# Routing stage of a graph layer with a mixture of experts: the f16 sums are added to the rows on VectorE from SBUF, and the TensorE products that carried them into PSUM are left out

## Chip, cores and metric

The kernel runs on one core of one Trainium2 chip. The metric is the device time of one execution in microseconds (us), taken as the median of several executions.

## What is computed

`x` has 50000 rows of 256 f32 values. First every edge adds a weighted, layer-normalised row in f16 to the row of its source; then a top-1 mixture of eight experts with a capacity works on the layer-normalised rows:

```python
H = layernorm(x).astype(float16)
agg = segment_sum(H[dst] * weight16[:, None], src, 50000)      # f16
x = x + agg.astype(float32)
h = layernorm(x)
logits = h @ gate_w + gate_b
idx = argmax(softmax(logits))
pos = cumsum(one_hot(idx))[...] - 1          # place of a token in its expert's queue
kept = pos < C
y = (relu(h @ w1[idx] + b1[idx]) @ w2[idx] + b2[idx]) * (prob * kept)
x = x + nan_to_num(y)
```

## The kernel before

Three stages run one behind the other, each in a block of its own that all five engines leave together. `edge_and_constants` gathers rows, normalises them, sums them per source row and adds the sums to `agg`, an f16 array in HBM. `route_tokens` is the stage of the change. `run_experts` takes the tokens of each expert in units and computes the two layers.

**The routing stage** works through the 50000 rows in S = 49 steps of 1024 rows (128 partitions, G = 8 rows on each). Rows live in rings: eight buffers of `x1` (f32), four of `at` (the f16 sums of 1024 rows). What each engine does in step s:

- **SP**, in `body`: it stores the finished rows of step s - 3 to `out` (line 537), loads the sums of step s into `at` (line 523) and the rows of step s into `x1` (line 531).
- **TensorE** (PE), in `body`: `aggregate(s + 2)` carries the sums of step s + 2 into PSUM, as eight products of a 128x128 f16 identity with 256 columns of `at` each (line 674), into `ps_A`. Then `turn` transposes the normalised rows `h`, 16 pieces of 128x128 in four quarters k = 0 to 3 (line 724), `gate` multiplies each quarter with the gate's weights, behind a product that brings in the bias (lines 706 and 710), and `rank` counts places in the queues for step s - 1 (lines 686 to 694). The order within a step is: aggregate, turn 0, turn 1, gate 0, turn 2, gate 1, turn 3, gate 2, rank, gate 3.
- **VectorE** (DVE), in `body`: `scales(s)` (lines 802 and 807), `add(s + 1)`, which adds `ps_A` to `x1` in one instruction of 128x2048 (line 781), `statistics(s + 1)` (lines 787 and 795), `choice(s - 1)`, the arg max of the logits (lines 817 to 832), and `slot(s - 2)`, each token's row in the queues (lines 847 to 864).
- **ScalarE** (ACT): it normalises the rows (line 636), takes the deviation of the next step behind the second quarter (line 607), and copies the transposed quarters to SBUF (line 646).
- **GpSimd** (POOL): for each step eight indirect DMAs that scatter the records of its tokens into `slots` (line 592), released by `slot_ready`.

The order is written out by hand: each engine runs its list in order and waits on semaphores. `agg_up` counts the steps whose sums stand in `ps_A`, `x1_ready` those that have been added. `ps_A` has one buffer, so `aggregate(s)` waits until `add(s - 1)` has read it. `choice(s)` waits for `gated` (the last product of gate 3 of step s), the first product of gate 0 waits for `hot_ready` of the step before and for ScalarE's first copy. VectorE and ScalarE run steps 8 to 47 as a loop whose body has eight steps, TensorE steps 8 to 39.

Of the kernel before, what the change touches and what calls it, by code (L numbers as in the profile page):

```python
# [383 lines left out]
def route_tokens(nc, ctx, t):  # L384
# [39 lines left out]
    BLANK = blank.shape[1] * P  # L424
    b1r = sb("b1r", [B1, P], F32)
    gb = sb("gb", [P, E], F32)
    ident16 = sb("ident16", [P, P], F16)
    stats = sb("t_stats", [P, G, 6], F32)
    std = sb("t_std", [P, 2, G], F32)
    shift = sb("t_shift", [P, 2, G], F32)  # L430
# [18 lines left out]
    slot_i = sb("slot_i", [P, RING, G], I32)  # L449
    ones, before, ident, eps = t["ones"], t["before"], t["ident"], t["eps"]  # L450

    ps_A = ctx.enter_context(nc.psum_tensor("ps_A", [P, G, D], F32))
    ps_T = ctx.enter_context(nc.psum_tensor("ps_T", [P, 2, 4, P], F32))
    ps_L = ctx.enter_context(nc.psum_tensor("ps_L", [P, 512], F32))
    ps_R = ctx.enter_context(nc.psum_tensor("ps_R", [P, 512], F32))
# [25 lines left out]
    vector_set = sem("t_vector_set")  # L481
    x_loaded = [sem(f"x_loaded{r}") for r in range(RING)]
    agg_loaded = [sem(f"agg_loaded{r}") for r in range(AGGS)]
    agg_up = sem("agg_up")
    x1_ready = sem("x1_ready")
    stats_ready = sem("t_stats_ready")
    std_ready = sem("t_std_ready")
# [20 lines left out]
    with nc.Block() as block:  # L508

        @block.sync  # L510
        def _(sp):
            sp.dma_start(gw[:], gate_w.rearrange("(k p) e -> p k e", p=P)).then_inc(consts, 16)
            sp.dma_start(gb[:], gate_b.partition_broadcast(P)).then_inc(consts, 16)
            sp.dma_start(b1r[:], b1.rearrange("e (k p) -> (e k) p", p=P)).then_inc(consts, 16)

            def load(i, r):
                s = RING * i + r
                b = base_of(i, r)

                if not (isinstance(i, int) and s < AGGS):  # L520
                    sp.wait_ge(agg_up, s + 1 - AGGS)
                    sp.nop(nofuse=True)
                sp.dma_start(at[:, r % AGGS], agg[bass.ds(b, STEP), :].rearrange("(p g) d -> p g d", g=G))\
                    .then_inc(agg_loaded[r % AGGS], 16)

                if not (isinstance(i, int) and i == 0):
                    sp.wait_ge(out_written[r], 16 * i)
                    sp.nop(nofuse=True)
                    sp.wait_ge(h_ready, BANKS * (s + 1 - RING))
                    sp.nop(nofuse=True)  # L530
                sp.dma_start(x1[:, r], x[bass.ds(b, STEP), :].rearrange("(p g) d -> p g d", g=G))\
                    .then_inc(x_loaded[r], 16)

            def store(i, r):
                sp.wait_ge(x1_ready, RING * i + r + 1)
                sp.nop(nofuse=True)
                sp.dma_start(out[bass.ds(base_of(i, r), STEP), :].rearrange("(p g) d -> p g d", g=G), x1[:, r])\
                    .then_inc(out_written[r], 16)

            def body(i, r):  # L540
                if not (isinstance(i, int) and RING * i + r < LEAD):
                    store(*before_of(i, r, LEAD))
                load(i, r)
            steps(sp, S, RING, body)
            n = S // RING
            for back in range(LEAD - 1, 0, -1):
                store(*before_of(n, 0, back))

            sp.wait_ge(out_written[RING - 1], 16 * n)
            store(n, 0)  # L550
            for r in range(RING):
                sp.wait_ge(out_written[r], 16 * (n + (r == 0)))

            sp.wait_ge(counts_ready, 1)
            sp.wait_ge(blank_set, 2)
            row = sp.value_load(first_blank[0:1, 0:1], min_val=0, max_val=E * QUEUE - BLANK)
            sp.dma_start(slots[bass.ds(row, BLANK), :].rearrange("(p s) w -> p s w", p=P), blank[:])\
                .then_inc(blanked_first, 16)
            sp.wait_ge(blanked_first, 16)
# [101 lines left out]
        @block.tensor  # L661
        def _(pe):
            pe.wait_ge(consts, 48)
            pe.transpose(ps_L[:, 0:B1], b1r[:], ident[0:B1, 0:B1]).then_inc(b1_turned, 1)
            pe.wait_ge(b1_ready, 1)

            def aggregate(i, r):
                s = RING * i + r
                pe.wait_ge(agg_loaded[r % AGGS], 16 * ((RING // AGGS) * i + r // AGGS + 1))

                if not (isinstance(i, int) and s == 0):
                    pe.wait_ge(x1_ready, s)
                for g in range(G):
                    last = pe.matmul(ps_A[:, g, :], ident16[:], at[:, r % AGGS, g, :], start=True, stop=True)
                last.then_inc(agg_up, 1)

            def rank(i, r):

                s = RING * i + r
                q = r % 2  # L680

                pe.wait_ge(hot_ready, s + 1)
                if not (isinstance(i, int) and s < 1):
                    pe.wait_ge(slot_ready, s)
                for g in range(G):
                    pe.matmul(ranks[:, 0:g + 1, :], before[:],
                              hot[:, q, g, :].unsqueeze(1).broadcast_to([P, g + 1, E]),
                              start=(g == 0), stop=False, skip_group_check=True)
                for g in range(G - 1):
                    pe.matmul(ranks[:, g + 1:G, :], upto[:],  # L690
                              hot[:, q, g, :].unsqueeze(1).broadcast_to([P, G - 1 - g, E]),
                              start=False, stop=False, skip_group_check=True)
                for g in range(G):
                    last = pe.matmul(ranks[:, G, :], ones[:], hot[:, q, g, :],
                                     start=False, stop=(g == G - 1), skip_group_check=True)
                last.then_inc(ranked, 1)

            def gate(i, r, k):
                s = RING * i + r
                q = r % 2  # L700
                pe.wait_ge(hT_ready, BANKS * s + k + 1)

                if k == 0:
                    if not (isinstance(i, int) and s < 1):
                        pe.wait_ge(hot_ready, s)
                    pe.matmul(logits, ident[:], gb[:].unsqueeze(1).broadcast_to([P, G, E]),
                              start=True, stop=False, skip_group_check=True)
                for g in range(k * G // BANKS, (k + 1) * G // BANKS):
                    for kd in range(KD):
                        last = pe.matmul(logits[:, g, :], hT[:, g * KD + kd, :], gw[:, kd, :],  # L710
                                         start=False, stop=(kd == KD - 1), skip_group_check=True)
                if k == BANKS - 1:
                    last.then_inc(gated, 1)

            def turn(i, r, k):
                s = RING * i + r
                q = r % 2
                pe.wait_ge(h_ready, BANKS * s + k + 1)

                if not (isinstance(i, int) and s < 1 and k < 2):  # L720
                    pe.wait_ge(hT_ready, BANKS * s + k - 1)
                for n in range(PER_BANK):
                    g, kd = divmod(k * PER_BANK + n, KD)
                    last = pe.transpose(ps_T[:, k % 2, n, :], h[:, q, g, kd * P:(kd + 1) * P], ident[:])
                last.then_inc(turned, 1)

            def body(i, r):
                s = RING * i + r
                if not (isinstance(i, int) and s > LAST - 2):
                    aggregate(*((i, r + 2) if r + 2 < RING else (i + 1, r + 2 - RING)))  # L730
                turn(i, r, 0)
                turn(i, r, 1)
                gate(i, r, 0)
                turn(i, r, 2)
                gate(i, r, 1)
                turn(i, r, 3)
                gate(i, r, 2)
                if not (isinstance(i, int) and s == 0):
                    rank(*before_of(i, r, 1))
                gate(i, r, 3)  # L740
            pe.wait_ge(vector_set, 1)
            pe.wait_ge(consts, 48)
            aggregate(0, 0)
            aggregate(0, 1)

            n = S // RING
            for r in range(RING):
                body(0, r)
            with pe.Fori(1, n - 1) as i:
                for r in range(RING):  # L750
                    body(i, r)
            for r in range(RING):
                body(n - 1, r)
            body(n, 0)
            rank(n, 0)

        @block.vector
        def _(v):
            v.tensor_copy(ident16[:], ident[:])
            v.memset(stride[:], float(STEP))  # L760
            v.memset(repeat[:], -float(REPEATED))
            v.memset(place[:, 1, G, :], 0.0)
# [13 lines left out]

            def add(i, r):
                s = RING * i + r
                v.wait_ge(agg_up, s + 1)
                v.wait_ge(x_loaded[r], 16 * (i + 1))  # L780
                v.tensor_tensor(x1[:, r], ps_A[:], x1[:, r], ALU.add).then_inc(x1_ready, 1)

            def statistics(i, r):
                s = RING * i + r
# [614 lines left out]
```

## Time and profile before

| | us |
|---|---|
| median of 3 executions | 3385.26 (3385.22, 3385.26, 3395.70) |
| the profiled execution | 3394.4 |
| its span, first to last instruction | 3392.8 |
| first add of the routing stage begins | 689.1 |
| last scatter of the routing stage ends | 1269.5 |
| GpSimd's first instruction in the experts' stage | 1277.1 |

Times in the rows below are us from the start of the span. A row of the timeline shows start, duration, engine, line, operation, output and inputs, the number of like instructions merged into it, and in brackets the idle time of the engine before it with what ended it. In a row of stretches each engine has its busy time and the number of instructions; `PEclk` is the TensorE clock that was granted, as a share of 2.4 GHz, so 0.50 is 1.2 GHz and 1.00 is 2.4 GHz.

### The profile page before, as it was taken

To read this page: it belongs to the slowest core of one execution; us is meant where nothing else is said; L and a number is where in the kernel's file an instruction comes from. 1 tells how busy PE (TensorE), PEld (TensorE's weight loads), DVE (VectorE), ACT (ScalarE), POOL (GpSimd) and SP (SyncE) were. 2 spreads that over 40 slices of the span, in tenths; PEclk is the share of its full clock that TensorE was granted. 3 is DMA by queue.
4 is the path that set the end of the run, shared out by engine and by line. 5 is a ranking of instruction groups with operands and counts; after the bars stand their busy time and mean duration, and the time that the engine had idled before them with its cause. 6 is when DMAs were issued, how large, how long until landed. Compare 5 with 4: busy or idle time off the path is not lost.

```text
span 3392.8 us, 63438 instructions
## 1 busy us (share of the span) xinstructions
PE 2869.8 (85%) x19982; PEld 2615.6 (77%) x19983; DVE 2205.6 (65%) x5548; ACT 1635.5 (48%) x2924; POOL 1878.9 (55%) x1680
## 2 busy tenths in 40 slices
PE   5623433289999965999999999999999999999998
PEld 4523333279899965898989898899998899898987
DVE  7743534366777744767677767767667676767766
ACT  3321212145556633655555555555556555555554
POOL 6788888747667765336354343636343454345333
PEclk9766666656656657999999999999999999999999
DMA  9544444377667713112112111212111121111111
GB/s 379 151 73 77 74 79 85 44 275 244 230 229 249 256 62 96 46 42 73 41 40 77 44 49 41 71 36 70 47 49 44 43 69 46 44 45 47 41 46 45
DMA packets 182242, 321.97 MB, mean 95 GB/s; under 512 B 97649, under 2 KB 124348, under 8 KB 166256
## 3 DMA queue, kind: packets, MB, share of 16 engines
q0 software_dynamic: 89696, 146.98, 16.9%
q1 hardware_dynamic: 92432, 173.71, 15.3%
q8 instruction: 43, 0.70, 0.1%
q14 instruction: 71, 0.58, 0.1%
HBM read 186.52 MB, written 138.79 MB: 96 GB/s over the span
## 4 chain that ended last, share of the span: by engine, by line
PE 58%; DVE 3%; issue 1%; DMA 0%; POOL 0%; DVEq 0%; SPq 0%; ACT 0%; ACTq 0%; POOLq 0%
PE u_Y L1336 29%; PE u_H L1322 27%; PE u_T L1304 2%; DVE y L1269 1%; DVE y L1264 0%; DVE yo L1283 0%; DVE yo L1280 0%; DVE low L1274 0%; DVE yo L1278 0%; POOL u_x L1128 0%; DMA u_x<-out_x,u_rec 0%; DVE hlo L1251 0%; DMA u_rec<-slots 0%; DVEq L1250 0%; POOL out_x L1153 0%
## 5 line engine op out<-in xcount | busy, mean ns | idle before, releaser
L1153 POOL DMA_INDIRECT out_x<-yo,u_token x348 | 435.8, 1252 | 762.6 <-DVE yo L1285 665.9
L1336 PE MATMUL u_Y<-whi,hhi 128*128 128x256 f32 x2784 | 787.5, 283 | 16.4 <-DVE hlo L1251 16.2
L1201 ACT ACTIVATE hm<-u_H,b1e 128x512 f32<-128x512 f32 (+1 forms) x736 | 489.2, 665 | 631.1 <-PE u_H L1322 605.5
L1336 PE MATMUL u_Y<-wlo,hhi 128*128 128x256 f32 x2784 | 779.0, 280 | 0.0
L1336 PE MATMUL u_Y<-whi,hlo 128*128 128x256 f32 x2784 | 778.7, 280 | 0.0
L1128 POOL DMA_INDIRECT u_x<-out_x,u_rec x380 | 395.1, 1040 | 367.1 <-issue 329.8
L1322 PE MATMUL u_H<-xhi,whi 128*128 128x512 f32 (+1 forms) x1472 | 571.5, 388 | 17.5 <-issue 17.5
L1322 PE MATMUL u_H<-xlo,whi 128*128 128x512 f32 (+1 forms) x1472 | 564.7, 384 | 0.0
L1322 PE MATMUL u_H<-xhi,wlo 128*128 128x512 f32 (+1 forms) x1472 | 564.3, 383 | 0.0
L1336 PEld LDWEIGHTS u_Y<-whi,hhi 128*128 128x128 f32 x2784 | 525.6, 189 | 19.0 <-DVE hlo L1251 19.0
L1336 PEld LDWEIGHTS u_Y<-wlo,hhi 128*128 128x128 f32 x2784 | 526.0, 189 | 0.0
L1336 PEld LDWEIGHTS u_Y<-whi,hlo 128*128 128x128 f32 x2784 | 525.4, 189 | 0.0
L592 POOL DMA_INDIRECT slots<-rec,slot_i x392 | 384.0, 980 | 188.6 <-issue 119.2
L1264 DVE TENSOR_TENSOR y<-u_Y,b2e 128x256 f32<-128x256 f32 x348 | 123.7, 417 | 528.0 <-PE u_Y L1336 527.8
L1205 ACT ACTIVATE hhi<-hm 128x512 fp32r<-128x512 f32 (+1 forms) x736 | 449.0, 610 | 23.4
L1251 DVE TENSOR_TENSOR hlo<-hm,hhi 128x512 fp32r<-128x512 f32 (+1 forms) x736 | 433.9, 657 | 28.3 <-ACT hhi L1205 24.3
L227 POOL DMA_INDIRECT agg<-sums,target x200 | 329.2, 1646 | 66.7 <-issue 60.0
L368 PE MATMUL ps_cnt<-ones,earlier 128*128 128x1 f16 x200 | 31.2, 168 | 369.1 <-DVE earlier L336 369.1
L1322 PEld LDWEIGHTS u_H<-xhi,whi 128*128 128x128 f32 x1472 | 277.0, 188 | 78.0 <-issue 19.1
L1322 PEld LDWEIGHTS u_H<-xhi,wlo 128*128 128x128 f32 x1472 | 277.2, 188 | 59.8
L1322 PEld LDWEIGHTS u_H<-xlo,whi 128*128 128x128 f32 x1472 | 277.2, 188 | 56.0
L368 PEld LDWEIGHTS ps_cnt<-ones,earlier 128*128 128x128 f16 x200 | 24.8, 130 | 374.4 <-DVE earlier L336 374.4
(149 smaller groups left out, 4761.2 us busy)
## 6 DMA issues: line engine op xcount, KB each, us to landing
x<-in_x SPq DMA_DIRECT2D x49, 1024.0 KB, 9.2
out_x<-x SPq DMA_DIRECT2D x49, 1024.0 KB, 5.0
agg<-zeros SPq DMA_DIRECT2D x25, 1024.0 KB
at<-agg SPq DMA_DIRECT2D x49, 512.0 KB, 5.8
raw<-in_L_ffn_w POOLq DMA_DIRECT2D x14, 1024.0 KB, 6.8
src_row<-in_src SPq DMA_DIRECT2D x25, 512.0 KB, 5.0
slots<-rec,slot_i POOLq DMA_INDIRECT x392
u_x<-out_x,u_rec POOLq DMA_INDIRECT x380
```

The costliest lines, as they stand in the source:

```text
L227: pool.indirect_dma_start(out=agg[:, :], out_offset=bass.IndirectOffsetOnAxis(ap=target[:, r, c:c + 1], axis=0), in_=sums[:, r, c, :], in_ ...
L368: last = pe.matmul(ps_cnt[:, c:c + 1], earlier[:, h, c, :], ones[:, 0:1], start=(c == 0), stop=True)
L592: pool.indirect_dma_start(out=slots[:, :], out_offset=bass.IndirectOffsetOnAxis(ap=slot_i[:, r, g:g + 1], axis=0), in_=rec[:, r, g, :], in ...
L1128: pool.indirect_dma_start(out=x1[:, s, :], out_offset=None, in_=out[:, :], in_offset=bass.IndirectOffsetOnAxis(ap=rec[:, s, TOKEN:TOKEN + ...
L1153: pool.indirect_dma_start(out=out[:, :], out_offset=bass.IndirectOffsetOnAxis(ap=token[:, s:s + 1], axis=0), in_=yo[:, s, :], in_offset=No ...
L1201: act.activation(hm[:, f, cols], ps_H[:, f % 2, cols], ACT.Relu, bias=b1e[:, f:f + 1])\
L1205: act.activation(hhi[:, f, cols], hm[:, f, cols], ACT.Copy).then_inc(hhi_ready, 1)
L1251: v.tensor_tensor(hlo[:, f, cols], hm[:, f, cols], hhi[:, f, cols].bitcast(F32), ALU.subtract)\
L1264: last = v.tensor_tensor(y[:, s, :], ps_Y[:, s, 0:D], b2e[:], ALU.add)
L1304: last = pe.transpose(ps_T[:, k, s * P:(s + 1) * P], hn[:, s, k * P:(k + 1) * P], ident[:])
L1322: last = pe.matmul(ps_H[:, f % 2, cols], w1_at(w, buf, k, f), a[:, k, cols], start=(j == 0), stop=(j == len(passes) - 1))
L1336: last = pe.matmul(ps_Y[:, s, 0:D], a[:, f, rows], w2_at(w, buf, f), start=(f == 0 and j == 0), stop=(f == KF - 1 and j == 2))
```

## The change

`add` takes the sums straight from `at` in SBUF and waits for their load instead of `agg_up`. `aggregate`, its 392 products, the f16 identity, `ps_A` and `agg_up` are gone. The load of `at` now waits for `x1_ready` of four steps before, since it is the add that frees the buffer.

```diff
-    ident16 = sb("ident16", [P, P], F16)
...
-    ps_A = ctx.enter_context(nc.psum_tensor("ps_A", [P, G, D], F32))
...
                 if not (isinstance(i, int) and s < AGGS):
-                    sp.wait_ge(agg_up, s + 1 - AGGS)
+                    sp.wait_ge(x1_ready, s + 1 - AGGS)
                     sp.nop(nofuse=True)
...
-            def aggregate(i, r):
-                s = RING * i + r
-                pe.wait_ge(agg_loaded[r % AGGS], 16 * ((RING // AGGS) * i + r // AGGS + 1))
-
-                if not (isinstance(i, int) and s == 0):
-                    pe.wait_ge(x1_ready, s)
-                for g in range(G):
-                    last = pe.matmul(ps_A[:, g, :], ident16[:], at[:, r % AGGS, g, :], start=True, stop=True)
-                last.then_inc(agg_up, 1)
...
-                if not (isinstance(i, int) and s > LAST - 2):
-                    aggregate(*((i, r + 2) if r + 2 < RING else (i + 1, r + 2 - RING)))
...
-            aggregate(0, 0)
-            aggregate(0, 1)
...
-            v.tensor_copy(ident16[:], ident[:])
...
             def add(i, r):
                 s = RING * i + r
-                v.wait_ge(agg_up, s + 1)
+                v.wait_ge(agg_loaded[r % AGGS], 16 * ((RING // AGGS) * i + r // AGGS + 1))
                 v.wait_ge(x_loaded[r], 16 * (i + 1))
-                v.tensor_tensor(x1[:, r], ps_A[:], x1[:, r], ALU.add).then_inc(x1_ready, 1)
+                v.tensor_tensor(x1[:, r], at[:, r % AGGS], x1[:, r], ALU.add).then_inc(x1_ready, 1)
```

TensorE's list from the end of step 1 to gate 0 of step 2, before (`ps_T` holds the transposed rows, `ps_L` the logits, `gb` the bias, `gw` the gate's weights):

```order
L710 MATMUL ps_L<-gw,hT 128x8 [waits hT_ready]
L710 MATMUL ps_L<-gw,hT 128x8 x3
L674 MATMUL ps_A<-at,ident 128x256 [waits x1_ready,agg_loaded0]
L674 MATMUL ps_A<-at,ident 128x256 x7
L724 MATMUL ps_T<-ident,h 128x128 [waits hT_ready,h_ready]
L724 MATMUL ps_T<-ident,h 128x128 x3
L724 MATMUL ps_T<-ident,h 128x128 [waits hT_ready,h_ready]
L724 MATMUL ps_T<-ident,h 128x128 x3
L706 MATMUL ps_L<-gb,ident 128x64 [waits hot_ready,hT_ready]
```

The same place with the change, where line numbers are 13 lower:

```order
L697 MATMUL ps_L<-gw,hT 128x8 [waits hT_ready]
L697 MATMUL ps_L<-gw,hT 128x8 x3
L711 MATMUL ps_T<-ident,h 128x128 [waits hT_ready,h_ready]
L711 MATMUL ps_T<-ident,h 128x128 x3
L711 MATMUL ps_T<-ident,h 128x128 [waits hT_ready,h_ready]
L711 MATMUL ps_T<-ident,h 128x128 x3
L693 MATMUL ps_L<-gb,ident 128x64 [waits hot_ready,hT_ready]
```

The eight products between the last gate of one step and the transposes of the next are gone, and with them TensorE's wait for `x1_ready`; nothing else on the engine changes its place.

VectorE's list in step 3, from the scales to the statistics of step 4, before:

```order
L802 RECIPROCAL rec<-t_std 128x8 [waits t_std_ready]
L807 SCALAR_TENSOR_TENSOR t_shift<-rec 128x8 [waits h_ready,t_scaled]
L781 TENSOR_TENSOR x<-ps_A,x 128x2048 [waits x_loaded4,agg_up]
L787 BN_STATS t_stats<-x 128x6 [waits x1_ready]
L787 BN_STATS t_stats<-x 128x6 x7
```

And with the change:

```order
L783 RECIPROCAL rec<-t_std 128x8 [waits t_std_ready]
L788 SCALAR_TENSOR_TENSOR t_shift<-rec 128x8 [waits h_ready,t_scaled]
L762 TENSOR_TENSOR x<-at,x 128x2048 [waits x_loaded4,agg_loaded0]
L768 BN_STATS t_stats<-x 128x6 [waits x1_ready]
L768 BN_STATS t_stats<-x 128x6 x7
```

The add keeps its place and its shape; its first input and one of its two waits are others.

## Rows read from the trace of the kernel before

**Rows 1.** The page: busy time of each engine, share of the span, instructions.

```profile
PE 2869.8 (85%) x19982; PEld 2615.6 (77%) x19983; DVE 2205.6 (65%) x5548; ACT 1635.5 (48%) x2924; POOL 1878.9 (55%) x1680
```

**Rows 2.** Stretches: start:end, length, busy PE, PEld, DVE, ACT, POOL, PEclk, DMA share, GB/s.

```profile
711.25:1244.56 533.31, 522.25 (x3872) 488.87 (x3870) 373.40 (x1398) 314.94 (x712) 364.88 (x373) 0.62 0.66 226
711.25:724.21 12.96, 12.96 (x83) 12.23 (x82) 7.05 (x25) 6.68 (x15) 0.00 (x0) 0.50 0.94 373
1233.23:1244.56 11.33, 11.29 (x73) 10.90 (x72) 2.11 (x11) 4.23 (x8) 8.59 (x10) 0.50 0.04 4
```

**Rows 3.** Waits, 711 to 1250: who for whom, us in total, times, longest.

```profile
POOL slots L592 <- DVE slot_i L864: 69.4, 22, 30.6
...
DVE rec L802 <- issue: 18.5, 4, 5.7
```

**Rows 4.** Timeline of POOL: the first scatter and the last.

```profile
727.55 1.06 POOL L592 DMA_INDIRECT slots<-rec,slot_i  x1 [30.64 <-DVE slot_i L864]
...
1268.49 0.98 POOL L592 DMA_INDIRECT slots<-rec,slot_i  x1 [0.30 <-issue]
```

**Rows 5.** Timeline of PE at 1.2 GHz: products, transposes, and both of the next step.

```profile
759.76 1.91 PE L724 MATMUL ps_T<-ident,h 128*128 128x128 f32 x8
...
771.05 1.87 PE L674 MATMUL ps_A<-at,ident 128*128 128x256 f16 x8
772.71 1.75 PE L724 MATMUL ps_T<-ident,h 128*128 128x128 f32 x8
```

**Rows 6.** Timeline of PE in the last step, which has no products.

```profile
1233.05 1.95 PE L724 MATMUL ps_T<-ident,h 128*128 128x128 f32 x8
1234.89 0.69 PE L706 MATMUL ps_L<-gb,ident 128*128 128x64 f32 x2
```

**Rows 7.** Stretches of steps 27 and 28, and the last two steps; columns as in Rows 2.

```profile
1023.40:1026.70 3.30, 3.30 (x31) 3.24 (x30) 3.27 (x6) 3.03 (x7) 2.39 (x3) 1.00 0.27 98
1026.80:1033.50 6.70, 6.70 (x53) 6.03 (x52) 4.66 (x26) 3.41 (x10) 5.17 (x6) 0.50 1.00 341
1222.20:1244.56 22.36, 21.47 (x141) 20.71 (x139) 4.74 (x26) 11.00 (x23) 17.11 (x18) 0.50 0.05 6
```

**Rows 8.** Timeline of PE ahead of the rise at 1023.4.

```profile
1019.98 1.87 PE L674 MATMUL ps_A<-at,ident 128*128 128x256 f16 x8
1021.64 1.87 PE L724 MATMUL ps_T<-ident,h 128*128 128x128 f32 x8
```

**Rows 9.** Timeline of ACT at the head of the stage.

```profile
701.46 0.31 ACT L607 ACTIVATE t_std<-rec,eps 128x8 f32<-128x8 f32 x1 [3.56 <-DVE rec L795]
```

**Rows 10.** Timeline of DVE: first slots, one step, slots of step 47.

```profile
726.43 0.17 DVE L864 SCALAR_TENSOR_TENSOR slot_i<-where,full 128x8 int32<-128x8 f32 x1
...
1009.98 0.22 DVE L817 TENSOR_REDUCE top<-ps_L 128x8 f32<-128x64 f32 x1 [4.38 <-PE ps_L L710]
...
1011.20 0.22 DVE L832 TENSOR_TENSOR hot<-cand,best 128x64 f16<-128x64 f32 x1
...
1012.91 2.29 DVE L781 TENSOR_TENSOR x<-ps_A,x 128x2048 f32<-128x2048 f32 x1
...
1018.05 0.64 DVE L795 BATCH_NORM_AGGREGATE rec<-t_stats 128x2 f32<-128x6 f32 x8
...
1247.04 0.17 DVE L864 SCALAR_TENSOR_TENSOR slot_i<-where,full 128x8 int32<-128x8 f32 x1
```

**Rows 11.** Groups by line and shape, 1500 to 3000: count, busy us, mean ns.

```profile
L1285 DVE TENSOR_TENSOR yo<-yo,keep 128x1024 f32<-128x1024 f32 x60 | 73.5, 1226 | 8.6
...
L1285 DVE TENSOR_TENSOR yo<-yo,keep 128x512 f32<-128x512 f32 x7 | 4.8, 693 | 1.0
```

**Rows 12.** Timeline of DVE and POOL in the experts' stage; L1280 reads two SBUF tiles.

```profile
1287.42 1.00 POOL L1128 DMA_INDIRECT u_x<-out_x,u_rec  x1 [0.31 <-issue]
...
1340.19 1.23 DVE L1280 TENSOR_TENSOR yo<-yo,low 128x1024 f32<-128x1024 f32 x1
1340.75 1.57 POOL L1128 DMA_INDIRECT u_x<-out_x,u_rec  x1 [0.30 <-issue]
```

More of the change, by code:

```diff
@@ L483, in route_tokens @@
     agg_loaded = [sem(f"agg_loaded{r}") for r in range(AGGS)]
-    agg_up = sem("agg_up")
     x1_ready = sem("x1_ready")
```

## The prediction, on record before the change ran

> **What bounds the kernel now.** I read the page first [rows 1]: TensorE is busy 85% of the span, but that mean mixes three stages, so the next view is the stretch of the routing stage alone. From the arg max of step 0 (711.25) to that of step 48 (1244.56) it lasts 533.31 us; TensorE is busy 522.25 of them, VectorE 373, GpSimd 365, and TensorE's clock is 0.62 (the first of [rows 2]). So TensorE sets the pace, at 533.31 / 48 = 11.11 us a step. Two things besides its own length shape it.
>
> The clock. A step at 1.2 GHz takes 12.96 us (the second of [rows 2]; the same from transposes to transposes, 759.76 to 772.71, [rows 5]). The mean is 11.11 only because the clock is at 2.4 GHz in pieces. What stands ahead of a piece is in the timeline: 1.66 us of products, at once followed by 1.75 us of transposes [rows 8], then a rise at 1023.4; it falls again when gate products and ranks follow (the first two of [rows 7]). The last two steps have no products in the kernel before either, since `aggregate` runs two steps ahead, and there the clock stays at 0.50 although TensorE is busy 21.47 of 22.36 us (the third of [rows 7]).
>
> GpSimd. From the first scatter (727.55) to the end of the last (1269.47) there are 541.9 us [rows 4]; of these it waited for slots 69.4 - 30.6 = 38.8 us in 21 waits [rows 3], so 392 scatters need 503.1: 1.284 us each from start to start, 10.27 a step. The stage ends with the last scatter, 24.9 us behind 1244.56.
>
> **What is removed, term by term.** The products end with the transposes behind them 1.66 us later (771.05 to 772.71, [rows 5]), so a step of 12.95 us becomes 11.29 at 1.2 GHz. The last step shows the new kind of step whole: 11.33 us, busy 11.29, without products, at 1.2 GHz (the third of [rows 2]). I take 11.30. From below, all of the group's own 1.87 us could go: 11.08. From above: 11.33.
>
> The clock with them. What preceded each rise, products and transposes back to back, is gone: now gate products stand ahead of the eight transposes and the bias and more gate products behind them, as in the last two steps. So I forecast 0.50 for the whole stage. Then 48 steps take 48 x 11.30 = 542.4 us against 533.3: **+9.1** (with 11.08 to 11.33: -1.5 to +10.5). The work that goes, 1.66 us a step, is outweighed by the time at 2.4 GHz that goes with it.
>
> The head of the stage gives nothing back. TensorE could turn step 0 earlier, but ScalarE's list has the deviation of step 1 (701.46, just released by VectorE's statistics, [rows 9]) ahead of its first copy, and the gate waits for that copy. So step 0 ends at 711.25 as now.
>
> **What is added or moved.** The add reads two SBUF tiles. The same operation with two SBUF inputs takes 693 ns for 512 columns and 1226 for 1024 [rows 11], 533 for each 512 more: 1226 + 2 x 533 = 2292 ns for 2048, against 2.29 us now [rows 10]. So VectorE gains and loses nothing. Its work in a step, from the arg max at 1009.98 to the end of the statistics at 1018.69, is 8.71 us [rows 10]; in a step of 11.30 it has 2.59 us over, so it doesn't set the pace. The add's new wait, for the load of `at`, ends long before: that load is issued three steps ahead. Its issue now waits for `x1_ready` of s - 3, but SP has just waited for a later count of `x1_ready` in front of the store of s - 3: nothing on SP comes later, and the rows' load behind it neither.
>
> VectorE's loop. Four times, at the end of the loop's body, VectorE stands still before line 802, 18.5 us in sum, 5.7 the longest [rows 3]. Cover for these is VectorE's spare time in a step, 2.59 us, and what the bias product has over: the arg max needs 1.44 us to `hot_ready` (1009.98 to 1011.42, [rows 10]), and the bias product comes 1.84 us behind the first transposes [rows 6]; together some 2.9 us. The rest reaches TensorE: 18.5 - 4 x 2.9 = **+6.9** (0 to 18.5). Their present cost lies in the 533.31, where slow steps have more cover.
>
> The tail. At 11.30 a step GpSimd (10.27) no longer lags. The slots of step 47 come at 1247.04 + 0.17, 2.65 us behind the last arg max [rows 10]; GpSimd starts 0.95 behind its slots (726.60 to 727.55, [rows 4, 10]) and needs 15 x 1.284 + 0.98 from there: it ends 23.8 us behind the last arg max, now 24.9: **-1.1**.
>
> GpSimd and the add. Here the trace of before has no row: it never runs a long operation with two SBUF inputs beside these scatters. The nearest is the experts' stage [rows 12]: a GpSimd issue takes 1.00 us alone, but the one at 1340.75 took 1.57; it began while VectorE's line 1280, with two SBUF inputs, was running, and it ended 0.90 us behind that operation's end at 1341.42. So an issue that begins inside such an operation waits for the operation's end. An add of 2.29 us would then hold up one issue a step, and the next could start 0.90 + 0.30 = 1.20 us behind the add's end. From there to the next add are 11.30 - 2.29 = 9.01 us; issues start at 1.20, 2.48, ... up to 1.20 + 6 x 1.284 = 8.90: seven, and an eighth is held inside the add. Eight a step is just what is needed, with 0.11 us to spare. From below: no hold, 0. From above: one issue slips in each step, see the third rival. I take **0**. The Trainium skill's page "SBUF — State Buffer" (section "Who interferes with whom") says that a VectorE instruction with two SBUF inputs and a GpSimd instruction that reads SBUF exclude each other for the whole instruction, and infers that making descriptors alone is not stopped by it. By the first half the add holds an issue up, which the row bears out, by the second it costs nothing.
>
> **Sum.** The profiled execution took 3394.4 us (span 3392.8). 3394.4 + 9.1 + 6.9 - 1.1 = 3409.3. This execution stands 9.1 above the median of 3385.26, and one of the three runs stands as high; where those 9 us arise no row tells. In the routing stage the length of a step hangs on where the pieces at 2.4 GHz fall, which can differ from run to run and would be gone; then 3409.3 is also the median after. Had they arisen elsewhere, 3400.2. I hold the first likelier and take **3407**. A measurement of this kernel can tell about 0.3% (10.2 us) from no change.
>
> **Rivals.**
>
> 1. Faster: TensorE still gets 2.4 GHz in pieces, as now, from transposes and gate products alone. Then its steps fall under 10 us, GpSimd's 10.27 decides, and its waits go: first scatter 1.7 us earlier, at 725.9, then 391 x 1.284 + 0.98 to 1228.9, 40.6 us earlier: 3354. It decides where the pace is under 10.27, and it needs that the add does not hold GpSimd up. For it speaks that TensorE is busy nearly all the time, against it the last two steps. The Trainium skill ("TensorE: Matmul & The Clock Gate", Part 1) calls the slow clock the state of an idle engine and the fast one that of a busy one; by that rule the busy routing stage would run at 2.4 GHz and this rival would hold, but the 0.62 disagrees.
>
> 2. No change: the pace is 11.08, VectorE's stops stay covered, and the spread lies elsewhere: 3394.4 - 1.5 - 1.1 = 3391.8, less 9.1 at the most 3382.7; or only one of the terms comes and the sum stays under 3395. For it: the loss of clock and the gain of work nearly cancel (+9.1 of 533).
>
> 3. Much slower, GpSimd becomes the bound: the 0.11 us to spare are not there, a seventh issue falls into the add, and only seven go out in 11.30 us. Eight then take 11.30 x 8 / 7 = 12.91, 1.61 more a step, 77 us over 48 steps: 3407 + 77 = 3484; where it happens in half of the steps, 3446. For it: the hold in [rows 12]. Against: the pattern settles by itself at one held issue a step.
>
> **Chances.** The forecast 0.64, rival 1 0.09, rival 2 0.15, rival 3 0.12. The forecast's own range goes from 3394 (no stops reach TensorE, spread half elsewhere) to 3422 (all 18.5 us do). The range that holds 8 in 10 takes in the upper part of rival 2 and the lower half of rival 3: 3388 to 3446. Slower: forecast and rival 3, 0.76; within 0.3%: 0.15; faster: 0.09.
>
> **What would show it.** After the change the stretch from the first to the last arg max should have a clock of 0.50 and steps of 11.3 us; the add 2.29 us; one scatter a step of 1.9 to 3 us, with GpSimd still waiting for slots; VectorE's four stops with TensorE waiting for `hot` behind them; the last scatter some 24 us behind the last arg max. A clock well over 0.50 or steps near 10.3 us would make the forecast wrong towards faster; GpSimd without waits and steps near 12.9, towards slower.

## The result and the profile after

The changed kernel takes 3426.52 us (median of 10 runs, 3421.46 to 3430.64), the kernel before, on the same chip, 3385.24 (10 runs, 3372.23 to 3409.02). The ratio is 1.0115, with a 95% interval of 1.0092 to 1.0138: slower by 41 us in the medians (39 by the ratio), 1.2%, where 22 were forecast. The profiled execution took 3428.25 us with a span of 3426.4, so between the two profiled spans there are 33.6 us to account for.

The page of the kernel after, its busy row, and the stretches that answer to [rows 2] (all 48 steps, the first step) with the tail behind the last arg max:

```profile
PE 2886.9 (84%) x19590; PEld 2654.4 (77%) x19591; DVE 2209.4 (64%) x5547; ACT 1638.6 (48%) x2924; POOL 1951.3 (57%) x1680
```

```profile
713.52:1256.42 542.90, 541.80 (x3504) 529.44 (x3503) 375.84 (x1399) 318.15 (x712) 418.80 (x360) 0.50 0.64 220
713.52:724.99 11.47, 11.47 (x75) 11.18 (x75) 7.10 (x25) 6.67 (x15) 0.00 (x0) 0.50 0.88 331
1256.42:1298.00 41.58, 0.86 (x23) 0.80 (x23) 7.57 (x47) 0.00 (x0) 31.82 (x33) 0.50 0.04 4
```

The 392 products are gone from the count, yet TensorE is busy 17 us longer over the whole span: in the routing stage it is at 0.50, the 1.2 GHz level, all the time, where it had 0.62. In the tail it is nearly all GpSimd that works, on 33 of its scatters. Cut at the first arg max, the last one, and the end of the last scatter, the span reads so:

| piece | before | after | difference | forecast |
|---|---|---|---|---|
| to the first arg max | 711.25 | 713.52 | +2.3 | 0 |
| 48 steps | 533.31 | 542.90 | +9.6 | +16.0 |
| last arg max to the last scatter's end | 24.91 | 41.57 | +16.7 | -1.1 |
| from there to the end | 2123.3 | 2128.4 | +5.1 | 0 |

The last piece, the experts' work, is from 2124.1 to 2133.7 us long in the profiles of the nine experiments below, in no order that follows their edits. I do not put its +5.1 down to the change; what sets it stays open.

The waits of the kernel after, 711 to 1300 (who for whom, us in total, times, longest), against [rows 3]:

```profile
POOL slots L589 <- issue: 113.1, 371, 0.3
POOL slots L589 <- DVE slot_i L845: 33.0, 21, 26.9
...
DVE rec L783 <- issue: 12.4, 4, 3.3
```

Of the 33.0 us that GpSimd waited for slots, 26.9 lie ahead of its first scatter. The other 20 waits have 6.1 us in sum, 0.3 each, which is the ordinary gap between two issues. So GpSimd never waits once it has begun (before: 38.8 us); **it ends the stage by its own work**. Its scatters, the same group before and after (count, busy us, mean ns; 700 to 1330):

```profile
L592 POOL DMA_INDIRECT slots<-rec,slot_i x392 | 384.0, 980 | 188.6 <-issue 119.2 <-DVE slot_i L864 69.4
```

```profile
L589 POOL DMA_INDIRECT slots<-rec,slot_i x392 | 450.6, 1150 | 146.1 <-issue 113.1 <-DVE slot_i L845 33.0
```

They are 66.6 us longer. Where this comes from is in the timeline of the kernel after: GpSimd, and then VectorE's adds, over two steps.

```profile
1000.24 2.19 POOL L589 DMA_INDIRECT slots<-rec,slot_i  x1 [0.30 <-issue]
1002.74 0.98 POOL L589 DMA_INDIRECT slots<-rec,slot_i  x1 [0.31 <-issue]
...
1009.15 0.98 POOL L589 DMA_INDIRECT slots<-rec,slot_i  x1 [0.30 <-issue]
1010.43 3.06 POOL L589 DMA_INDIRECT slots<-rec,slot_i  x1 [0.30 <-issue]
1013.80 0.98 POOL L589 DMA_INDIRECT slots<-rec,slot_i  x1 [0.30 <-issue]
...
1020.22 0.98 POOL L589 DMA_INDIRECT slots<-rec,slot_i  x1 [0.30 <-issue]
1021.50 0.98 POOL L589 DMA_INDIRECT slots<-rec,slot_i  x1 [0.31 <-DVE slot_i L845]
1022.78 2.11 POOL L589 DMA_INDIRECT slots<-rec,slot_i  x1 [0.30 <-issue]
```

```profile
999.29 2.29 DVE L762 TENSOR_TENSOR x<-at,x 128x2048 f32<-128x2048 f16 x1
...
1010.35 2.29 DVE L762 TENSOR_TENSOR x<-at,x 128x2048 f32<-128x2048 f16 x1
...
1021.75 2.29 DVE L762 TENSOR_TENSOR x<-at,x 128x2048 f32<-128x2048 f16 x1
```

The issue that begins inside an add (1000.24, 1010.43, 1022.78) ends 0.85 us behind that add's end (1001.58, 1012.64, 1024.04) whenever it began; the others take 0.98 to 1.01. In the whole stage 45 issues are long, one in each add that has scatters beside it, by 67.0 us together, 1.49 each. The first of them ends 0.93 us behind its add, the others 0.84 to 0.86.

What matters is how many issues go out between one add and the next. From the held issue of one add to that of the next, GpSimd gets out seven issues here first (1000.24 up to 1010.43) and then eight (1010.43 up to 1022.78). The adds stand 11.06 and 11.40 us apart. The seventh issue behind an add starts 2.29 + 0.85 + 0.31 + 6 x 1.284 = 11.15 us after that add's start: at 11.40 it slips in ahead of the next add, and an eighth is held; at 11.06 it is itself the held one. The first adds with scatters beside them, 738.86 to 772.77, stand 11.27 to 11.33 us apart: there eight go out each time and the held issue takes 1.99 to 2.05 us. Of the 44 intervals between held issues, the 15 whose adds stand 10.83 to 11.09 us apart have seven issues, 21 of 11.27 us and more have eight, and at VectorE's four stops ten and six follow each other: 337 issues where 8 x 44 = 352 are needed. The 15 missing ones take 15 x 1.284 = 19.3 us; the tail is 17.8 longer than the 23.8 forecast.

### The profile page after: what moved, and what is told of

Its sections match the earlier page's. It is cut to its first block, busy times and chain, and to the rows that moved or that the text cites. A ratio compares the mean times of both kernels' runs of the same rounds, so it can differ in the third digit from the quotient of the medians.

```text
span 3426.4 us, 62608 instructions
## 1 busy us (share of the span) xinstructions
PE 2886.9 (84%) x19590; PEld 2654.4 (77%) x19591; DVE 2209.4 (64%) x5547; ACT 1638.6 (48%) x2924; POOL 1951.3 (57%) x1680
## 4 chain that ended last, share of the span: by engine, by line
PE 58%; DVE 2%; issue 1%; DMA 0%; POOL 0%; DVEq 0%; ACT 0%; SPq 0%; ACTq 0%; POOLq 0%
PE u_Y L1317 29%; PE u_H L1303 27%; PE u_T L1285 2%; DVE yo L1264 0%; DVE y L1245 0%; DVE yo L1261 0%; DVE y L1250 0%; POOL u_x L1109 0%; DMA u_x<-out_x,u_rec 0%; DVE low L1255 0%; DVE yo L1259 0%; POOL out_x L1134 0%; DMA u_rec<-slots 0%; DVE hlo L1232 0%; DMA out_x<-yo,u_token 0%
## 5 line engine op out<-in xcount | busy, mean ns | idle before, releaser
L1134 POOL DMA_INDIRECT out_x<-yo,u_token x348 | 434.9, 1250 | 765.5 <-DVE yo L1266 668.4
L1317 PEld LDWEIGHTS u_Y<-whi,hhi 128*128 128x128 f32 x2784 | 525.6, 189 | 19.3 <-DVE hlo L1232 19.3
L589 POOL DMA_INDIRECT slots<-rec,slot_i x392 | 450.6, 1150 | 146.1 <-issue 113.1
L697 PEld LDWEIGHTS ps_L<-gw,hT 128*128 128x128 f32 x1568 | 356.1, 332 | 0.0
L697 PE MATMUL ps_L<-gw,hT 128*128 128x8 f32 x1568 | 347.9, 351 | 0.0
L1303 PEld LDWEIGHTS u_H<-xhi,whi 128*128 128x128 f32 x1472 | 277.0, 188 | 77.8 <-issue 18.5
```

What stands on the lines that cost most here:

```text
L589: pool.indirect_dma_start(out=slots[:, :], out_offset=bass.IndirectOffsetOnAxis(ap=slot_i[:, r, g:g + 1], axis=0), in_=rec[:, r, g, :], in ...
L1134: pool.indirect_dma_start(out=out[:, :], out_offset=bass.IndirectOffsetOnAxis(ap=token[:, s:s + 1], axis=0), in_=yo[:, s, :], in_offset=No ...
L1303: last = pe.matmul(ps_H[:, f % 2, cols], w1_at(w, buf, k, f), a[:, k, cols], start=(j == 0), stop=(j == len(passes) - 1))
L1317: last = pe.matmul(ps_Y[:, s, 0:D], a[:, f, rows], w2_at(w, buf, f), start=(f == 0 and j == 0), stop=(f == KF - 1 and j == 2))
```

## The experiments

Theory A has two limits, of which the later one ends the stage. TensorE's: without products the clock stays at 0.50, a step takes 11.27 us, and the last scatter can end 23.8 us behind the last arg max, at 1280.2. GpSimd's: one held issue for each add, ending at 1298.0. In the kernel before these were 1268.4 and, with its 38.8 us of waits taken off, 1230.7. The rivals in general: the clock alone is the loss, with the tail as its consequence; the hold alone is; or a further wait that the summary of waits hides. The expectations name the theories by letters, with a number for each. Each ratio is to executions of the kernel before on the same chip as that run (medians 3383.9 to 3390.5 us), so between rows the ratios compare better than the medians. None of the kernels leaves out part of the computation; the "filler" products are extra work whose result nobody reads. Numbers are medians; times of arg maxes and scatters are those of the profiled execution.

| kernel | median, us | ratio to before [95%] | first arg max | 48 steps | clock | last scatter ends | scatters, mean ns |
|---|---|---|---|---|---|---|---|
| before (the profile read above) | | | 711.25 | 533.31 | 0.62 | 1269.47 | 980 |
| after | 3426.5 | 1.0115 [1.0092, 1.0138] | 713.52 | 542.90 | 0.50 | 1297.99 | 1150 |
| e1_filler | 3421.9 | 1.0097 [1.0079, 1.0114] | 710.84 | 531.47 | 0.62 | 1296.49 | 1148 |
| e2_act_psum | 3445.9 | 1.0168 [1.0148, 1.0187] | 714.22 | 580.78 | 0.50 | 1318.77 | 980 |
| e3_pieces | 3418.3 | 1.0086 [1.0069, 1.0103] | 716.71 | 547.21 | 0.50 | 1287.69 | 998 |
| e5_filler_pieces | 3400.7 | 1.0024 [1.0007, 1.0041] | 716.93 | 535.75 | 0.62 | 1276.44 | 1002 |
| e6_before_warm8 | 3456.3 | 1.0204 [1.0177, 1.0231] | 711.06 | 603.32 | 0.58 | 1338.12 | 979 |
| e7_before_warm12 | 3358.8 | 0.9924 [0.9905, 0.9942] | 709.82 | 476.92 | 0.86 | 1231.26 | 979 |
| e8_after_all | 3465.3 | 1.0238 [1.0216, 1.0260] | 719.91 | 592.39 | 0.60 | 1338.82 | 999 |
| e9_after_pieces_warm12 | 3379.4 | 0.9967 [0.9948, 0.9987] | 720.92 | 503.07 | 0.83 | 1257.90 | 1003 |
| e10_after_warm12 | 3424.7 | 1.0105 [1.0079, 1.0131] | 715.14 | 534.04 | 0.80 | 1303.08 | 1148 |

**e1_filler: give the clock back, keep the add.** The kernel after, with eight products of the old shape in their old place.

```
+    ps_A = ctx.enter_context(nc.psum_tensor("ps_A", [P, G, D], F32))
...
+            def filler(count):
+                for g in range(count):
+                    pe.matmul(ps_A[:, g, :], before[:], fill[:], start=True, stop=True)
...
                 s = RING * i + r
+                filler(G)
                 turn(i, r, 0)
```

> The changed kernel with eight filler products of 128x256 per step where the carrying products stood (their result is read by nobody). Theory A (the pace after the change is set by the clock, which rises only behind products and transposes back to back, and GpSimd's lag at the end by the add's two SBUF inputs): the clock between the first and the last arg max is back near 0.6, TensorE's steps near 11.1 us as before the change, but GpSimd still has one or two issues of 2 to 3 us a step and still needs 11.2 us or more a step, so the last scatter stands at 1280 to 1297 and the whole at 3408 to 3424. Rival B (the clock explains the whole loss): the whole is back within 5 us of the kernel before, near 3385. Rival C (the clock does not hang on the products): the clock stays at 0.50 and steps get 1.66 us longer, 12.95; the whole near 3500.

The stretch of its 48 steps and its scatters:

```profile
710.84:1242.31 531.47, 523.22 (x3888) 490.12 (x3886) 373.94 (x1398) 315.98 (x712) 408.81 (x350) 0.62 0.66 226
```

```profile
L591 POOL DMA_INDIRECT slots<-rec,slot_i x392 | 450.2, 1148 | 146.4 <-issue 118.9 <-DVE slot_i L853 27.3 <-ACT token L620 0.3
```

Clock and pace are those of [rows 2] again, within 2 us, and the last scatter still ends 1.5 us before that of the kernel after: the tail has grown to 54.2 us. So the clock is lost with the products, as forecast, and its return buys almost nothing while the add holds GpSimd. The clock alone is not the loss, as rival B had it.

**e2_act_psum: take the hold away by another engine.** ScalarE copies the sums into PSUM; VectorE's add has one SBUF input again.

```
+            def carry(i, r, half):
...
+                for g in (4 * half, 4 * half + 2):
+                    last = act.activation(ps_A[:, g:g + 2, :], at[:, r % AGGS, g:g + 2, :], ACT.Copy)
+                last.then_inc(agg_up, 1)
...
-                v.tensor_tensor(x1[:, r], at[:, r % AGGS], x1[:, r], ALU.add)
+                v.tensor_tensor(x1[:, r], ps_A[:], x1[:, r], ALU.add)
```

> The changed kernel, but ScalarE copies the f16 sums into PSUM (four instructions of 128x512 a step, in its pauses) and VectorE adds from PSUM as before the change; no products on TensorE. Theory A: clock 0.50 and steps of 11.3 us as after the change; every issue of GpSimd back at 0.98 us, no lag, the last scatter about 24 us behind the last arg max (after the change 41.6), the first arg max 2 us earlier than after the change; the whole 17 to 20 us under the changed kernel, near 3407. Rival B (clock alone, the lag costs nothing): no more than 3 us from the changed kernel. Rival D (ScalarE becomes the bound, 6.6 us of work and 2.4 more): steps longer than 11.3.

Its waits, 711 to 1320:

```profile
DVE x L794 <- ACT ps_A L630: 148.5, 42, 4.7
POOL slots L591 <- DVE slot_i L877: 126.7, 47, 31.3
...
PE ps_L L725 <- DVE hot L845: 35.0, 47, 2.8
```

The hold is gone (980 ns) and so is GpSimd's lag: it waits for slots in 47 places and ends 23.77 us behind the last arg max. But VectorE's add waits for ScalarE, `hot` comes late, and TensorE waits 35.0 us for it: steps of 12.1 us. The time that I expected was missed by 39 us, the first arg max too (714.22, 2 us earlier than after was expected), and the longer steps of rival D came. What the kernel shows is that the long issues belong to the add's second SBUF input.

**e3_pieces: take most of the hold away, keep the low clock.** The add in eight parts of 128x256, so that an issue waits for a short one.

```
-                v.tensor_tensor(x1[:, r], at[:, r % AGGS], x1[:, r], ALU.add).then_inc(x1_ready, 1)
+                for g in range(G):
+                    last = v.tensor_tensor(x1[:, r, g], at[:, r % AGGS, g], x1[:, r, g], ALU.add)
+                last.then_inc(x1_ready, 1)
```

> The changed kernel with the add in eight instructions of 128x256 in place of one of 128x2048. Theory A (an issue that begins inside an operation with two SBUF inputs waits for that operation's end): the longest issue falls from 3.07 to about 1.4 us, GpSimd needs 10.3 to 11.0 us a step and keeps up, the last scatter 24 us behind the last arg max; VectorE's add takes 3.3 us in sum; clock 0.50, steps 11.3; the whole 12 to 17 us under the changed kernel, 3410 to 3415. Rival E (the two share a port by bandwidth, so that the sum of the add's time counts): issues lengthened as much in sum, the lag stays, the whole within 4 us of the changed kernel.

Two rows of its timeline, one add and the issue that begins inside it, and its first add:

```profile
1015.93 2.77 DVE L763 TENSOR_TENSOR x<-at,x 128x256 f32<-128x256 f16 x8
1016.46 1.09 POOL L589 DMA_INDIRECT slots<-rec,slot_i  x1 [1.08 <-DVE slot_i L847]
```

```profile
686.88 9.49 DVE L763 TENSOR_TENSOR x<-at,x 128x256 f32<-128x256 f16 x8 [3.84 <-DMA x<-in_x]
```

An issue inside the add takes 1.09 us, 1.31 at most in the stage, and the tail is 23.77: TensorE's limit now ends the stage, as A has it. It is 8 us faster than after, less than the 12 to 17 expected: 17.8 us come back in the tail, but the 48 steps are 4.3 us longer and the first arg max is 3.2 later. The 4.3 lie at VectorE's four stops (pairs of steps such as 13.07 + 11.01 us, where the kernel after has 11.85 + 11.05); at the head, the first add takes 9.49 us in pieces, beside GpSimd's split of the gate weights.

**e5_filler_pieces: both.** The edits of e1 and e3 together.

> Both: filler products and the add in eight pieces. Theory A: clock near 0.6, TensorE's steps near 11.1, GpSimd little held, so the whole is near the kernel before, 3380 to 3395; the two repairs together give back what the change cost. Rival B: the same as the filler alone. Rival E: no better than the filler alone.

Undoing the clock alone brings 4.6 us, the hold alone 8.2, both 25.8 (in the ratios about 6, 10 and 31): this is what two limits look like of which the later one counts. The median lies 6 us above the expected range; its first arg max (716.93) is 5.7 later than that of the kernel before.

**e6_before_warm8, e7_before_warm12: what is the clock worth without the change?** The kernel before with filler products in the gate's part of a step, four ahead of the ranks and four behind them; in e7, whose edit is shown, four more behind the first gate group.

```
                 gate(i, r, 0)
+                warm(4)
                 turn(i, r, 2)
...
                 gate(i, r, 2)
+                warm(4)
                 if not (isinstance(i, int) and s == 0):
                     rank(*before_of(i, r, 1))
+                warm(4)
                 gate(i, r, 3)
```

> The kernel before the change with eight more filler products a step (128x256, four ahead of the ranks and four behind them, into unused columns of the logits' bank, read by nobody). Theory A (in the kernel before, TensorE's pace hangs on the clock, and GpSimd's 10.27 us a step stands just under it): the clock is over 0.8, TensorE's fast steps grow from 8.6 to 9.5 us, GpSimd becomes the bound at 10.27 without a hold (its issues 0.98), its waits for slots fall from 38.8 to under 15 us, the last scatter at 1230 to 1250; the whole 20 to 40 us under the kernel before, 3350 to 3370. Rival C (the clock does not follow the products): 0.62 or less, steps 0.9 to 1.7 us longer, the whole 40 to 80 us over it.

> The same with twelve filler products, four more behind the first gate. Theory A: clock at or near 1.0, steps of TensorE 9.9 us, GpSimd still the bound at 10.27; the whole within 10 us of the run with eight. Rival C as there, 60 to 110 us over the kernel before.

The 48 steps of e7, and its waits of GpSimd, 711 to 1240:

```profile
709.82:1186.74 476.92, 452.71 (x4448) 422.76 (x4446) 372.78 (x1399) 317.31 (x712) 349.50 (x358) 0.86 0.73 253
```

```profile
POOL slots L593 <- issue: 115.2, 378, 0.3
POOL slots L593 <- DVE slot_i L874: 36.5, 14, 32.6
```

e6 missed: the clock stays at 0.58, and the fillers only lengthen the steps, as its rival C had it. In e7 it is 0.86 (near 1.0 was expected, and a time within 10 us of e6; it is 97 us less), TensorE's steps fall under GpSimd's 10.27 us, GpSimd's waits behind the first (32.6) shrink to 3.9 us, and its last scatter ends at 1231.26; the formula of the prediction's first rival gave 1228.9. At 3358.8 us this kernel is **faster than both**, and here GpSimd's limit is 1231 where the add has one SBUF input.

**e8_after_all, e9_after_pieces_warm12, e10_after_warm12: the same clock behind the change.** e8 is e5 with the eight fillers of e6, e9 is e5 with the twelve of e7, e10 is e1 with those twelve, so its add is one instruction.

> The changed kernel with the add in eight pieces, the filler products in the old place and the eight more around the ranks. Theory A: clock over 0.8; GpSimd the bound, held by the pieces for some 0.2 us a step (10.45), so the last scatter at 1240 to 1260 (first arg max 5 us later than before the change); the whole 3355 to 3380, some 5 to 15 us over the kernel before with the same filler products. Rival E (the add's time is shared with GpSimd however it is cut): GpSimd near 11.2 us a step, the whole near 3400.

> The changed kernel with the add in eight pieces, the eight filler products in the old place and the twelve of the run that beat the kernel before. Theory A (clock up, hold small): clock over 0.8, GpSimd the bound at 10.27 plus some 0.2 us a step for the pieces, first arg max 5 us later than before the change, the last scatter at 1240 to 1252; the whole 3362 to 3378, faster than the kernel before and 5 to 20 us slower than the one with twelve fillers that adds from PSUM. Rival: the clock stays near 0.6 and the whole is over 3420.

> The same twenty filler products, but the add in one instruction as in the change. Theory A (with TensorE at 2.4 GHz the hold by the add with two SBUF inputs alone bounds the stage): clock over 0.7, TensorE ahead, GpSimd with no waits for slots and 11.2 to 12 us a step, the last scatter at 1280 to 1320 and the whole 3405 to 3450, that is 40 us or more over the run with the add in pieces. Rival B (the hold costs nothing once the clock is back): as the run with pieces, within 5 us.

The 48 steps of e9, and of e10 with its scatters:

```profile
720.92:1223.99 503.07, 473.24 (x4464) 441.82 (x4462) 394.24 (x1720) 317.51 (x712) 367.02 (x366) 0.83 0.69 235
```

```profile
715.14:1249.18 534.04, 491.48 (x4464) 458.28 (x4462) 373.47 (x1398) 317.37 (x712) 409.08 (x350) 0.80 0.64 222
```

```profile
L591 POOL DMA_INDIRECT slots<-rec,slot_i x392 | 450.2, 1148 | 152.3 <-issue 117.7 <-DVE slot_i L861 34.3 <-ACT token L620 0.3
```

e8 missed as e6 did. e9 came within 2 us of the expected times, though its last scatter (1257.90) is 6 us later than expected. e10 is the sharpest test of A: with the clock at 0.80 it is no faster than the kernel after (3424.7), and 45 us slower than e9, which differs in the add's pieces alone. Its scatters have the 450 us of e1 and of the kernel after: in all three, 45 issues are held, by 66 to 67 us together, though the adds of e1 and e10 stand 8.3 to 16.3 us apart. So the hold by itself ends the stage at 1296 to 1303, at each of the three clocks (0.50, 0.62, 0.80). The expectations of e3, e5, e6, e7 and e8 erred on the clock, the head or the stops, and that of e2 on what ScalarE's copies cost; none erred on the hold.

## Why the prediction was right and where it failed

**The direction and the clock: right.** The clock is 0.50 for all 48 steps, the step 11.33 us in the first seven and 11.27 in most others (forecast 11.30), +8.0 us for the pace against +9.1. e1, with products of that shape in that place again, has 0.62. The Trainium skill ("TensorE: Matmul & The Clock Gate", Part 1) has a busy engine at the fast clock. The trace disagrees, more plainly than that of the kernel before with its 0.62: TensorE is busy 541.80 of 542.90 us, at 0.50.

**The add's own time: right but for two.** From the third on it takes 2.29 us.

**The failed step: "GpSimd and the add ... I take 0".** The mechanism was right to a tenth: an issue that begins inside the add ends 0.85 us behind it (0.90 forecast), one in each step. What failed was the balance of eight a step "with 0.11 us to spare". It was worked out with adds at equal distances. In the first steps that holds. Later the steps are still equal, but the adds are not: outside the four stops they stand 10.83 to 11.70 us apart. One reason is in VectorE's small operations ahead of the add, here line 837 in two steps:

```profile
1009.57 0.17 DVE L837 TENSOR_SCALAR full<-where 128x8 f32<-128x8 f32 x1
...
1020.78 0.41 DVE L837 TENSOR_SCALAR full<-where 128x8 f32<-128x8 f32 x1
```

The first began 0.42 us into the scatter of 1009.15; the second 0.56 us into that of 1020.22, and it ended with that scatter, at 1021.2. So it is in the whole stage: begun up to 0.44 us into a scatter, this operation takes 0.17 us; begun 0.54 us into it or later (25 times), it ends with the scatter, up to 0.43 us long. The hold works both ways, and it shifts the adds. Where they stand less than 11.15 us apart, the seventh issue falls into the next add, and the pattern does not settle at eight a step. A kernel with evenly spaced adds was not run. So rival 3 came true in part: 15 issues short, +17.8 us against the forecast tail, where its "half of the steps" would have been 39. The forecast that GpSimd still waits for slots, and ends 24 us behind the last arg max, was wrong with it (0.3 us, 41.6).

The Trainium skill ("SBUF — State Buffer", section "Who interferes with whom") has the add exclude a GpSimd instruction that reads SBUF. The 45 held issues agree, as each reads `slot_i`, a tile in SBUF. The page infers that the making of descriptors alone is not stopped by such an add. The trace does not speak against that: 33 issues that had begun 0.13 to 0.97 us ahead of an add went on beside it and took their 0.98 us. So it is the beginning of an issue that waits; what the issue does in it, no run shows. The prediction's step to a price of 0 did not rest on this inference, but on the balance above.

**The stops of VectorE: over-sized.** They are 12.4 us in four, not 18.5, and the four places cost 1.6 us together (pairs such as 11.85 + 11.05 instead of 2 x 11.27), against +6.9. I carried the lengths from [rows 3] into a kernel in which they are shorter; why they are is not settled. (The cover that I put at 2.9 us adds up to 2.99, 0.4 us in the sum; with 12.4 us of stops the same working gives +0.4, against the 1.6 measured.)

**The head: missed.** I saw no change ahead of the first arg max. These are the first two adds of the kernel after, GpSimd's split of the gate weights there, and the same split before:

```profile
689.30 2.74 DVE L762 TENSOR_TENSOR x<-at,x 128x2048 f32<-128x2048 f16 x1 [3.71 <-DMA x<-in_x]
...
696.20 0.65 DVE L788 SCALAR_TENSOR_TENSOR t_shift<-rec 128x8 f32<-128x8 f32 x1
696.78 3.42 DVE L762 TENSOR_TENSOR x<-at,x 128x2048 f32<-128x2048 f16 x1
```

```profile
687.41 13.91 POOL L580 TENSOR_TENSOR wlo<-raw,whi 128x512 fp32r<-128x512 f32 x8
```

```profile
687.08 9.83 POOL L583 TENSOR_TENSOR wlo<-raw,whi 128x512 fp32r<-128x512 f32 x8
```

The adds lose 0.45 and 1.13 us, line 788 0.48, and the start is 0.20 later: 2.26 of the +2.3.

In sum, the 3409.3 forecast for a profiled execution became 3428.25: the price taken at 0 was 17.8, the stops came 5.3 cheaper and the pace 1.1, the head cost 2.3, and 5.1 lie in the experts' stage, where I cannot place them. The difference of the two medians is larger than that of the spans, as the profiled execution of before lay above its median. The runs after spread over 9 us, those before over 37. That fits the reading that the spread came from where the pieces at 2.4 GHz fall. The experiments fit it too: 27 us in e5 (clock 0.62, TensorE's limit the later one), 6.5 in e1 (0.62, GpSimd's the later one), 3 in e3 (0.50). It was not tested apart.

The measured 3426.5 lies above the forecast's own range, which ended at 3422; the wider range, 3388 to 3446, holds it because it took in the lower half of rival 3. That the miss is only 20 us has some luck in it: the hold and the head cost more than forecast, and the stops and the pace, costing less, took 6 us of that back.

## What to carry to other kernels

Where two engines are within some per cent of each other, work out the end of the stage for each of them by itself and take the later: undoing one cost of such a change shows little, undoing both shows most of the loss. A margin of 1% of a step (0.11 of 11.30 us) holds only if the thing that it is counted from comes evenly; look at the distances of the events themselves, not of the steps, and take the upper bound if they differ by more than the margin. And work taken off a busy TensorE can lengthen its step: look for a stretch that already has the new mix, and read its granted clock.

## What was not expected of the hardware

- Two instructions with two SBUF inputs each, VectorE's add and GpSimd's weight split, slow each other: 2.29 to 3.42 us for the add, 9.83 to 13.91 for the eight instructions of the split. Cut into eight parts beside the eight splits, the first add took 9.49 us in e3.
- A hold does not depend on how long the issue has been inside: issues begun 0.07 to 1.15 us into an add end about 0.85 us behind it, whenever they began; an issue that began just ahead of the add (1021.50, with the add at 1021.75) takes its 0.98.
- Eight filler products a step left the clock at 0.58 and cost 70 us in the steps (e6); with twelve it was 0.86 and the steps fell from 11.1 to 9.9 us (e7). The four more stand in another place of the step; whether their number or their place counts was not run.
